# A two-layer graph network on one core: output bias by an adding transfer, edge work in another order

**Profile.** How to read it: one execution, slowest core, us unless ns; L and a number is a source line. 1 busy time by engine, 2 the same in 40 slices (tenths; PEclk the granted TensorE clock), 3 DMA queues, 4 the chain that set the end, 5 groups by cost and what they waited for, 6 DMA issues and landing times.

```text
span 2371.5 us, 38040 instructions
## 1 busy us (share of the span) xinstructions
PE 2236.2 (94%) x11138; PEld 1436.5 (61%) x11138; DVE 1950.3 (82%) x7314; ACT 1616.5 (68%) x3092; POOL 1853.4 (78%) x1527
## 2 busy tenths in 40 slices
PE   3899999999999999999999999999987999999997
PEld 2566666666666666666666666666653555555554
DVE  7889889889989988988988998898856677667663
ACT  3778877887887887888788788788742333433332
POOL 5888888888788888878877878888627888888876
PEclk8999999999999999999999999999998999999999
DMA  5455565655655556555455555555435444444441
GB/s 153 131 159 154 158 168 143 171 173 144 164 161 152 161 156 170 143 165 173 141 167 167 148 163 157 158 154 158 134 97 148 134 131 139 136 131 130 132 144 58
DMA packets 185564, 351.16 MB, mean 148 GB/s; under 512 B 37833, under 2 KB 90839, under 8 KB 185358
## 3 DMA queue, kind: packets, MB, share of 16 engines
q1 hardware_dynamic: 131150, 245.61, 32.1%
q0 software_dynamic: 51744, 101.48, 19.2%
q10 hardware_dynamic: 2464, 1.64, 0.2%
HBM read 220.91 MB, written 129.25 MB: 148 GB/s over the span
## 4 chain that ended last, share of the span: by engine, by line
PE 42%; DVE 28%; issue 10%; POOL 10%; ACT 9%; DMA 1%; POOLq 0%; SPq 0%; ACTq 0%; DVEq 0%
PE psV L331 16%; PE psU L331 9%; DVE room L698 9%; PE psD L344 8%; DVE room L706 8%; ACT a_room L531 6%; DVE room L806 5%; POOL out L930 4%; POOL room L926 4%; PE psD L331 4%; PE psT L326 3%; DVE a_t L698 2%; PE psU L344 2%; DVE a_room L706 2%; ACT a_room L522 1%
## 5 line engine op out<-in xcount | busy, mean ns | idle before, releaser
L531 ACT ACTIVATE room<-room,an_shift,an_rstd 128x128 f32<-128x128 f32 x1568 | 622.7, 484 | 8.3 <-DVE an_shift L690 8.3
L671 DVE BATCH_NORM_STATS2 an_stats<-room 128x6 f32<-128x128 f32 x2352 | 481.7, 278 | 8.5 <-DMA room<-x 5.1
L353 PE MATMUL psD<-W2bs,room 128*128 128x128 f32 x3136 | 402.1, 281 | 0.0
L353 PEld LDWEIGHTS psD<-W2bs,room 128*128 128x128 f32 x3136 | 364.8, 191 | 44.4 <-issue 44.4
L326 PEld LDWEIGHTS psT<-ident,room 128*128 128x128 f32 x1960 | 226.9, 142 | 205.3 <-issue 138.3
L930 POOL DMA_INDIRECT row_map_scratch<-edge_row,rowidx x196 | 285.1, 1455 | 59.7 <-issue 59.7
L326 PE MATMUL psT<-ident,room 128*128 128x128 f32 x1960 | 259.4, 276 | 64.4 <-ACT room L531 43.9
L926 POOL DMA_INDIRECT src_row<-row_map_scratch,srcc x196 | 271.9, 1387 | 59.7 <-issue 59.7
L940 POOL TENSOR_TENSOR room<-room,free_b 128x1024 f32<-128x1024 f32 x98 | 232.0, 2368 | 108.9 <-DVE room L706 99.6
L521 ACT ACTIVATE room<-psT 128x1024 f32<-128x1024 f32 (+1 forms) x294 | 251.8, 875 | 19.5 <-PE psT L326 19.5
L926 POOL DMA_INDIRECT room<-x_scratch,src_row x196 | 197.2, 1006 | 75.8 <-issue 56.7
(11 more groups left out here) (118 smaller groups left out, 3873.1 us busy)
## 6 DMA issues: line engine op xcount, KB each, us to landing
room<-x SPq DMA_DIRECT2D x98, 512.0 KB, 4.3
room<-x POOLq DMA_DIRECT2D x98, 512.0 KB
x_scratch<-room SPq DMA_DIRECT2D x98, 512.0 KB, 3.3
out<-room SPq DMA_DIRECT2D x98, 512.0 KB, 4.1
a_room<-edge_attr_T SPq DMA_DIRECT2D x49, 256.0 KB
a_same<-same_scratch SPq DMA_DIRECT2D x49, 256.0 KB, 3.5
x_scratch<-a_room SPq DMA_DIRECT2D x49, 256.0 KB, 4.4
room<-x_scratch SPq DMA_DIRECT2D x49, 256.0 KB, 3.2
```

The lines of the kernel that those rows point to most:

```text
L353: last = pe.matmul(tile(ps, j), tile(part, j), weights[:, h, :], start=False, stop=(h == len(parts) - 1 and j == first + TILES - 1))
L531: last = act.activation(tile(dst, j), tile(src, j), func, bias=an.shift[r][:, c:c + 1], scale=an.rstd[r][:, c:c + 1])
L671: last = dve.bn_stats(norms.stats[b % 2][:, first + j, :], tile(src, j))
```

**Starting point.**

| | before |
|---|---|
| median of the runs | 2374.41 us |
| profiled execution, its time | 2373.26 us |
| its span | 2371.5 us |
| mean granted TensorE clock | 0.989 of full |
| busy, whole span: PE, DVE, ACT, POOL | 94%, 82%, 68%, 78% |
| busy in 100 to 1650 us: PE, DVE, ACT, POOL | 1506.6, 1401.1, 1264.8, 1259.0 us of 1550 |
| DMA share of the 16 engines in 100 to 1650 us | 0.57 |

**Task.**

```python
h = relu(layernorm(x))
m = relu([h[src], h[dst], edge_attr] @ msg_W1 + msg_b1) @ msg_W2 + msg_b2
agg = segment_sum(m, dst)
x = x + layernorm(h + relu([h, agg] @ upd_W1 + upd_b1) @ upd_W2 + upd_b2) * gamma + beta
h = relu(layernorm(x))
m = relu([h[src], edge_attr] @ W1a + b1a) @ W1b + b1b
agg = segment_mean(m, dst)
x = x + relu([h, agg, u] @ W2a + b2a) @ W2b + b2b
```

**Modification.** The bias products, the rows that they read and the three-way split of the bias on VectorE are gone. The host hands over wide_b2b, the bias repeated eight times in one row. In step s GpSimd issues a transfer that adds this row to all partitions of x1 of pair s-3, after the norms of x1 have been read and x1 has been stored; VectorE's last addition waits for it. ScalarE takes the square root of the variances ahead of the edge norms in even steps, and VectorE's addition a_t comes after the inversion and the edge scan. Declarations of the four removed tiles, the argument list and the load of the bias for the split are left out of the diff below.

```diff
@@ -163,11 +158,11 @@
         ident_ready, iota_ready, const_ready, b2a_ready = map(sem, ("ident_ready", "iota_ready", "const_ready", "b2a_ready"))
         L = sems("lists", "idx same scan ends carry carry_col count rcount same_out counts_out rcount_out map_out")
         W = sems("folded", "pe dve rows_in")
-        bias_in, bias_chain, bias_rows_in = map(sem, ("bias_in", "bias_chain", "bias_rows_in"))
         S = sems("batch", "stats link var sd norms")
         N = sems("n", "xn hb hT_ps hT u_ps uT d_ps t z zb x1n h1T_ps h1T v0_ps v1_ps v0T v1T o_ps out")
         n_x_in, n_x1_in, n_x1_stored = (slot_sems(f"n_{w}", 4) for w in ("x_in", "x1_in", "x1_stored"))
         n_out_stored = slot_sems("n_out_stored", 2)
+        n_x1_biased = slot_sems("n_x1_biased", 4)
         A = sems("a", "hb xsn xdn sd_ps sdT m_ps mT sum u_ps uT o_ps t z zb new")
         a_xs_in, a_attr_in, a_stored = (slot_sems(f"a_{w}", 2) for w in ("xs_in", "attr_in", "stored"))
         a_xd_in = slot_sems("a_xd_in", 4)
@@ -250,10 +244,6 @@
                     sp.dma_start(counts_d[1], counts_lo).then_inc(L["counts_out"], 16)
                     sp.wait_ge(L["same_out"], 16)
                     sp.wait_ge(L["counts_out"], 32)
-                if s == 1:
-                    sp.wait_ge(bias_chain, 5)
-                    for r in range(3):
-                        sp.dma_start(bias_rows[r:r + 1, :], bias_parts[:, r, :]).then_inc(bias_rows_in, 16)
                 if s == 2:
                     sp.wait_ge(L["rcount"], 2)
                     sp.dma_start(rcount_d, rcount).then_inc(L["rcount_out"], 16)
@@ -345,15 +335,6 @@
                                          stop=(h == len(parts) - 1))
                 return last
 
-            def biased_rows_product(ps, parts, weights, first):
-
-                pe.matmul(ps[:, first * P:(first + TILES) * P], ones3[:, :], bias_rows[:, :], start=True, stop=False)
-                for j in range(first, first + TILES):
-                    for h, part in enumerate(parts):
-                        last = pe.matmul(tile(ps, j), tile(part, j), weights[:, h, :], start=False,
-                                         stop=(h == len(parts) - 1 and j == first + TILES - 1))
-                return last
-
             def fold_first():
                 pe.wait_ge(edge_w_in, 32)
                 pe.wait_ge(last_w_in, 32)
@@ -409,8 +390,6 @@
                             ).then_inc(A["m_ps"], 1)
                 p = s - 3
                 if pair(p):
-                    if p == 0:
-                        pe.wait_ge(bias_rows_in, 48)
                     pe.wait_ge(N["v0T"], p + 1)
                     pe.wait_ge(N["v1T"], p + 1)
                     if pair(p + 3):
@@ -418,7 +397,7 @@
                     else:
                         pe.wait_ge(N["out"], p - 1 + 1)
                     for half_ in range(2):
-                        biased_rows_product(psD, [n_v0T[p % 2], n_v1T[p % 2]], W2bs, TILES * half_).then_inc(N["o_ps"], 1)
+                        rows_product(psD, [n_v0T[p % 2], n_v1T[p % 2]], W2bs, TILES * half_, TILES).then_inc(N["o_ps"], 1)
                 p = s + 1
                 if pair(p):
                     pe.wait_ge(N["hT"], p + 1)
@@ -569,6 +548,10 @@
                     relu(n_v1T[p % 2][:, :], psV[:, :], b2a_full[:, 1:2]).then_inc(N["v1T"], 1)
                     act.wait_ge(N["v0_ps"], p + 1)
                     relu(n_v0T[p % 2][:, :], psU[:, :], b2a_full[:, 0:1]).then_inc(N["v0T"], 1)
+                if -2 <= s <= LAST_BATCH:
+                    act.wait_ge(S["var"], s + 3)
+                    act.activation(an.sd[s % 2][:, :], an.sumsq[s % 2][:, :], ACT.Sqrt, bias=eps[:, :], scale=1.0 / D
+                                   ).then_inc(S["sd"], 1)
                 e = k
                 if even and edge(e):
                     act.wait_ge(S["norms"], 2 * e - 1 + 3)
@@ -578,10 +561,7 @@
                     if edge(e - 2):
                         act.wait_ge(A["t"], e - 2 + 1)
                     norm(2 * e - 1, XD, TILES, a_xdn[e % 2], a_xd[e % 4]).then_inc(A["xdn"], 1)
-                if -2 <= s <= LAST_BATCH:
-                    act.wait_ge(S["var"], s + 3)
-                    act.activation(an.sd[s % 2][:, :], an.sumsq[s % 2][:, :], ACT.Sqrt, bias=eps[:, :], scale=1.0 / D
-                                   ).then_inc(S["sd"], 1)
+                e = k
                 if not even and edge(e):
                     act.wait_ge(A["m_ps"], e + 1)
                     if edge(e - 1):
@@ -758,22 +738,9 @@
                 dve.wait_ge(L["rcount"], 1)
                 dve.reciprocal(rcount, count3).then_inc(L["rcount"], 1)
 
-            def bias_split():
-
-                dve.wait_ge(bias_in, 16)
-                for part in range(3):
-                    dve.tensor_copy(tiles(bias_parts[:, part, :]), bias_rest[:, part, :].unsqueeze(1).broadcast_to([1, TILES, P])
-                                    ).then_inc(bias_chain, 1)
-                    if part < 2:
-                        dve.wait_ge(bias_chain, 2 * part + 1)
-                        dve.tensor_tensor(bias_rest[:, part + 1, :], bias_rest[:, part, :], bias_parts[:, part, 0:P],
-                                          ALU.subtract).then_inc(bias_chain, 1)
-                        dve.wait_ge(bias_chain, 2 * part + 2)
-
             for r in range(2):
                 last = dve.memset(an.stats[r][:, :, :], 0.0)
             dve.memset(one[:, :], 1.0)
-            dve.memset(ones3[:, :], 1.0)
             dve.memset(eps[:, :], LN_EPS).then_inc(const_ready, 1)
             dve.wait_ge(const_ready, 1)
 
@@ -800,6 +767,7 @@
                 if pair(p):
                     if pair(p - 2):
                         dve.wait_ge(n_out_stored[p % 2], landed(p - 2, 2))
+                    dve.wait_ge(n_x1_biased[p % 4], landed(p, 4))
                     for half_ in range(2):
                         dve.wait_ge(N["o_ps"], 2 * p + half_ + 1)
                         part = slice(half_ * GROUP, (half_ + 1) * GROUP)
@@ -830,11 +798,6 @@
                     last.then_inc(S["stats"], 1)
                     dve.wait_ge(S["stats"], s + 3)
                     variances(an, s % 2, S["link"], s + 3).then_inc(S["var"], 1)
-                e = k - 1
-                if even and edge(e):
-                    dve.wait_ge(A["o_ps"], e + 1)
-                    dve.wait_ge(A["hb"], e + 1)
-                    dve.tensor_tensor(a_t[:, :], a_xdn[e % 2][:, :], psV_lo, ALU.add).then_inc(A["t"], 1)
                 if s == -2:
                     lists_first()
                 if s == -1:
@@ -864,10 +827,13 @@
                         dve.wait_ge(A["u_ps"], e - 2 + 1)
                     dve.tensor_tensor_scan(a_sum[e % 2][:, :], a_same[:, :], a_mT[:, :], before, ALU.mult, ALU.add
                                            ).then_inc(A["sum"], 1)
+                e = k - 1
+                if even and edge(e):
+                    dve.wait_ge(A["o_ps"], e + 1)
+                    dve.wait_ge(A["hb"], e + 1)
+                    dve.tensor_tensor(a_t[:, :], a_xdn[e % 2][:, :], psV_lo, ALU.add).then_inc(A["t"], 1)
                 if s == -1:
                     lists_third()
-                if s == 0:
-                    bias_split()
 
 
 
@@ -970,6 +936,11 @@
                 p = s - 1
                 if pair(p):
                     add_in(n_x1[p % 4][:, :], node_rows(x, p), n_x1_in[p % 4])
+                p = s - 3
+                if pair(p):
+                    pool.wait_ge(N["x1n"], p + 1)
+                    pool.wait_ge(n_x1_stored[p % 4], landed(p, 4))
+                    add_in(n_x1[p % 4][:, :], wide_b2b.broadcast_to([P, PAIR]), n_x1_biased[p % 4])
                 e = k + 2
                 if not even and edge(e):
                     if edge(e - 4):
@@ -1057,6 +1028,7 @@
                   a["L1_gnn_b2a"], a["L1_gnn_u"][0]]
     arrays["bias_columns"] = np.ascontiguousarray(np.concatenate([v.reshape(-1, P) for v in columns_of]).T)
     arrays["free_rows"] = np.stack([a["L0_gnn_ln_gamma"], a["L0_gnn_ln_beta"], a["L1_gnn_b2b"], a["L0_gnn_upd_b2"]])
+    arrays["wide_b2b"] = np.tile(a["L1_gnn_b2b"], PAIR_TILES)[None, :]
     for k in ("msg_W1", "msg_W2", "upd_W1", "upd_W2"):
         arrays[k] = a["L0_gnn_" + k]
     for k in ("W1a", "W1b", "W2a", "W2b"):
```

More of the change, by code:

```diff
@@ L29, in build @@
 def build(nc, x, edge_attr_T, src_cols, dst_cols, next_cols, dst_rows, prev_rows,
-          bias_columns, free_rows, msg_W1, msg_W2, upd_W1, upd_W2, W1a, W1b, W2a, W2b, out):
+          bias_columns, free_rows, wide_b2b, msg_W1, msg_W2, upd_W1, upd_W2, W1a, W1b, W2a, W2b, out):
     n_nodes, D = x.shape
@@ L75, in build @@
         b2a_full = sb("b2a_full", [P, 2])
[L77 to L80, removed]
         msg_W2T = sb("msg_W2T", [P, P])
@@ L233, in _ @@
             sp.dma_start(prevr, prev_rows).then_inc(rows_in, 16)
-            sp.dma_start(bias_rest[:, 0, :], free_rows[2:3, :]).then_inc(bias_in, 16)
             for s in range(FIRST, END):
```

**Forecast.** The prediction took GpSimd to become the bound of the first phase: 34.97 - 1.61 + 2.5 = 35.9 us per period, 0.9 us more, +44 us over 49 periods, second phase unchanged. It predicted 2416 us, range 2344 to 2436.

**After the run.** Run time went up by 2.9%.

The kernel after took 2444.03 us (median of 6 runs, 2442.26 to 2449.45), the kernel before 2374.90 us (6 runs, 2371.34 to 2378.34): a ratio of 1.0293, 95% interval 1.0279 to 1.0308. It is 69 us slower. The prediction had the direction, with 2416 us, and the time lies above its range, which ended at 2436.

The account below looks back on a forecast made before the run.

Parts of the forecast that it names:

- GpSimd becomes the bound: 34.97 - 1.61 + 2.5 = 35.9 us: First phase: period less GpSimd's idle 1.61 us plus 2.5 us of new transfer issues, 0.9 us more per two-step period.
- The reordering helps: First phase, ScalarE's square root and VectorE's edge addition moved: together 0.3 to 0.9 us per period, had they the floor to themselves.
- The bias products are not worth their size: First phase, TensorE: removing two bias products per step saves at most 1.5 us per period, alone not worth that.
- the 3.61 us issue shrinks once the phases shift: GpSimd's stretched issue shrinks, giving it room: 0.6 us per period gained, 2345 us; faster by over 0.2% had chance 0.28.
- 50 MB more should not bind: Transfer queues: the 50 MB of added transfers were expected not to bind; no time was put on them.

**Why the prediction was right in direction and wrong in size.**

**The main cause, as measured.** The change gives GpSimd one more transfer to issue in every step, and GpSimd had almost no room: 1.69 us of idle time in a period of 34.97 us, which covers two steps. With the transfer it idles nowhere in the steady part, its own instructions fill 36.4 us on average, and VectorE waits for its sum (3.30 and 1.62 us in one period). Of the 1.47 us that the period grew by, the transfers' own issues account for 0.2 (1.9 us less the idle 1.69), and 1.26 us come from GpSimd's 16 indirect issues, which got longer. Without the transfer (and so without the output bias), all else as in the kernel after, the kernel took 2358.7 us against 2375.2 before; with it 2444.0. It is the issue that costs and not the bytes: with 64 KB for 512 KB per transfer the time was 2446.1 us, and with the same bytes in two issues 2552.9 us.

**"GpSimd becomes the bound: 34.97 - 1.61 + 2.5 = 35.9 us": right in mechanism.** The idle time went, and the sum's form holds. Its terms were mis-sized, in both directions:

- The issue was put at 1.26 us per step (0.96 us and a gap of 0.30). Behind another transfer it costs less: both together take 2.25 us against 1.32 and 1.26 before, so 0.93 to 0.96 us per step, 1.9 per period and not 2.5.
- The step that failed is that GpSimd's other work would stay as it was, or get shorter. Its 16 indirect issues per period took 19.48 us before and 20.74 after, 1.26 us more. This term was missing; with it 49 periods give 72 us for the 69 measured, where the prediction had 44 (which makes 2418 us; it states 2416). Without it, and with the issue at its measured price, the sum would have come to only 10 us: that the forecast came as near as it did is owed to the issue priced too high, which is luck.

**Where the missing term comes from.** Per period the indirect issues took 19.5 us in the kernel before, 20.2 with the two new orders put into it, 20.0 with the transfer and the old orders, and 20.7 with both. So the orders bring about 0.8 us and the transfer about 0.5, each whether or not the other is there.

VectorE's affine, the scan and the additions around them are runs of operations with hardly a pause. This is VectorE in the kernel after around two of the long issues of GpSimd (2.82 us at 813.12 and 3.71 us at 831.37):

```profile
810.78 2.18 DVE L678 SCALAR_TENSOR_TENSOR room<-room,an_mean,free_b 128x128 f32<-128x128 f32 x8
812.88 2.18 DVE L686 SCALAR_TENSOR_TENSOR room<-room,an_rstd,free_b 128x128 f32<-128x128 f32 x8
814.99 1.28 DVE L774 TENSOR_TENSOR room<-psD,room 128x512 f32<-128x512 f32 x2
...
830.96 2.18 DVE L686 SCALAR_TENSOR_TENSOR room<-room,an_rstd,free_b 128x128 f32<-128x128 f32 x8
833.06 1.13 DVE L678 SCALAR_TENSOR_TENSOR a_t<-a_t,an_mean,free_b 128x128 f32<-128x128 f32 x4
834.22 1.14 DVE L686 SCALAR_TENSOR_TENSOR a_room<-a_t,an_rstd,free_b 128x128 f32<-128x128 f32 x4
```

Both long issues start and end (815.94 and 835.08) inside such a run, the first 0.33 us before the end of its last operation (816.27). With nothing changed but short pauses of VectorE after every second tile of the affine's second part, the issues for the row map fell from a mean of 1555 to 1094 ns, and the kernel from 2444.0 to 2421.7 us. The longest indirect issue fell from 3.72 to 1.77 us. That shows that it is VectorE which stretches GpSimd's issues; the other kernels, whose engines are shifted against each other in other ways, all keep one of 3.6 to 3.7 us, so a mere shift does not remove it. Why only some issues under such a run are stretched stays open (see the end).

The Trainium skill's page "SBUF — State Buffer", section "SBUF: two separate sides", says that VectorE and GpSimd share a pair of SBUF ports under an exclusive lock, which a VectorE instruction in a two-port mode takes, or one with two inputs in SBUF against a GpSimd instruction that reads SBUF. For the transfers that GpSimd issues, the same section says that GpSimd cannot write their descriptors while VectorE runs in a two-port mode. The affine's operations have two inputs in SBUF; whether an indirect issue counts as an instruction that reads SBUF, no run here shows. The pauses' effect agrees with such a lock, but four issues under the affine that took 0.97 to 1.02 us do not look held up by it.

**"The reordering helps": true without the transfer, false with it.** Put into the kernel before by themselves, the two orders (square root ahead of the edge norms, the edge addition behind the inversion) gave 2360.0 us, 15 us less than before: 0.38 us per period, near the lower end of the forecast 0.3 to 0.9. With the transfer in place and the old orders the kernel took 2408.7 us (ratio 1.0168, interval 1.0119 to 1.0216), and with the new orders 2444.0 (1.0293). So the same moves that save 15 us where TensorE, ScalarE and VectorE bound the period cost about 30 where GpSimd does. The 0.8 us per period that the orders add to GpSimd's issues says why: without the transfer they fall into its idle 1.69 us and cost nothing, with the transfer that idle time is used up, and 0.8 x 49 = 39 us come on top. In the first half of the phase the kernel after has an issue of 2.82 us where that with the old orders has 1.02, and the period there is 36.7 us on average against 35.0 in most periods. VectorE's affine lay over the issue in both kernels, so what stretches the one and not the other is not shown.

The prediction added up gains and losses as if they were independent. With the old orders its sum, 2374 + 44, would have been within 10 us of the measurement, again by luck: there the transfers cost about 0.2 us per period beyond the idle time and the longer issues 0.5, which is about 34 us over the phase, and in the trace nearly all of it lies in the second half.

**"The bias products are not worth their size": right where it was measured.** TensorE's busy time fell by 85 us. The kernels that differ in these products and their preparation alone, both with the new orders and without the transfer, took 2360.0 us with them and 2358.7 without. In the kernel before, the chain of waits between 200 and 1600 us passes through no bias product.

**The rival, "the 3.61 us issue shrinks once the phases shift": wrong.** It is 3.71 us in the kernel after and 3.62 with the old orders. It does shrink when VectorE pauses (no indirect issue took over 1.77 us then), so the suspicion that it is stretched from outside was right, but nothing in this change makes VectorE pause there.

**"50 MB more should not bind": right.** The share of the transfer engines between 200 and 1600 us was 0.72 in the kernel after and 0.60 with the small transfer, at the same time within 0.1%. Nor is it TensorE's clock: the mean granted clock was 0.984 of full in the kernel after and 0.977 with the small transfer, again at the same time, and 0.969 in the faster kernel with the pauses.

What stays open: the removal of the bias products with the old orders and no transfer was not run, and which property of an issue or of VectorE's run decides whether it is stretched is not shown. With the pauses the kernel stays at 2421.7 us because another chain takes over, of TensorE, ScalarE and VectorE: its periods are 35.1 us, and 36.7 us when TensorE's granted clock falls to half after a wait of about 2 us, against 34.6 us without transfer and pauses.

**What to carry to other kernels.**

Moving work off the busiest engine is worth what the engine that takes it has idle in the same period: here 1.69 us, against 1.9 us of issues and 1.3 us of side effects. Count a transfer issued by GpSimd by the issue (here 1.3 us by itself and 0.85 to 0.96 us behind another, for 64 KB as for 512 KB), so make few and large ones, and look first for idle time before GpSimd's own instructions. Its issues under VectorE's long unbroken runs took up to 3.7 us for 1 here; while GpSimd has idle time this is hidden, when it is near its bound it counts in full, and an order of VectorE that gains in one kernel can lose in the next: measure the order again, together with the change.

**What the runs showed of the hardware that was not expected.**

- Adding waits to VectorE made the kernel faster, 2444.0 to 2421.7 us, and took the longest indirect issue of GpSimd from 3.72 to 1.77 us.
- An adding transfer of 64 KB and one of 512 KB cost GpSimd the same, 1324 and 1323 ns; one directly behind another adds 0.85 to 0.96 us.
- Not every issue under a VectorE run is stretched. With the old orders VectorE was in its affine from 813.34 to 817.7 us, and four indirect issues in that time (813.41 to 818.31) took 0.97 to 1.02 us each, while in the kernel after one that started at 813.12, just after the affine's second part began, took 2.82. The longest ones have an end in common: those of 3.61, 3.62 and 3.71 us (the kernel before, the one with the transfer and the old orders, the kernel after) all ended 0.81 to 0.86 us after VectorE began the second part of the edge affine, where it waits for its own result. Which part of an issue is held up, and what lets the others through, these runs do not tell.
- With the pauses in VectorE, TensorE waited 1.96 us at the same place in two periods in a row; the first wait was followed by a granted clock of 0.51 of full (822 to 824 us), the second by 1.00 (857 to 860 us).
